# Phase 1 of a transformer layer with a written instruction order on every engine, and ten identity products ahead of the first weights

**Profiler page.** How to read it: one execution, slowest core, us unless ns; L and a number is a source line. 1 busy time by engine, 2 the same in 40 slices (tenths; PEclk the granted TensorE clock), 3 DMA queues, 4 the chain that set the end, 5 groups by cost and what they waited for, 6 DMA issues and landing times.

```text
span 210.6 us, 4581 instructions
## 1 busy us (share of the span) xinstructions
PE 184.5 (88%) x1434; PEld 141.0 (67%) x1434; DVE 139.3 (66%) x410; ACT 113.9 (54%) x295; POOL 143.4 (68%) x284
## 2 busy tenths in 40 slices
PE   0487889999999999999997877699759999999994
PEld 0334557788777788777786754134537899999993
DVE  0508777877668776774777444565336998888872
ACT  2204446786686876678765660055304666566651
POOL 2538597958898886877559691950027999996570
PEclk9999999999999999999999995579999999999999
DMA  5379927999960000000000000000000001110122
GB/s 149 71 213 368 338 68 247 340 372 321 376 159 3 0 2 3 2 3 2 0 3 0 2 3 0 0 3 0 3 0 0 2 29 48 51 53 34 42 78 75
DMA packets 19657, 18.23 MB, mean 87 GB/s; under 512 B 1273, under 2 KB 15442, under 8 KB 19634
## 3 DMA queue, kind: packets, MB, share of 16 engines
q1 hardware_dynamic: 18802, 17.29, 26.2%
q10 hardware_dynamic: 832, 0.66, 1.1%
HBM read 15.84 MB, written 2.10 MB: 85 GB/s over the span
## 4 chain that ended last, share of the span: by engine, by line
PE 73%; POOL 7%; DVE 5%; SPq 4%; issue 4%; ACT 3%; DMA 2%; DVEq 0%; POOLq 0%
PE ps L895 12%; PE ps L1106 7%; PE ps L954 6%; PE ps L1072 5%; PE ps L1015 4%; SPq L257 4%; PE ps L925 4%; PE ps L941 3%; PE ps L1096 3%; PE ps L903 3%; PE ps L979 3%; PE ps L1081 3%; PE ps L1089 3%; DMA X<-in_L_attn_x_dram 2%; PE ps L916 2%
## 5 line engine op out<-in xcount | busy, mean ns | idle before, releaser
L895 PE MATMUL ps<-Wproj,xnT 128*128 128x512 f32 x64 | 33.2, 643 | 2.7 <-DVE ex L702 1.1
L442 POOL TENSOR_TENSOR pr<-ft,rsm 128x256 f32<-128x256 f32 x32 | 19.4, 632 | 7.0 <-DVE rsm L822 7.0
L435 POOL TENSOR_TENSOR xnT<-xn,head 128x256 f32<-128x256 f32 x16 | 12.0, 755 | 16.6 <-DVE xn L801 16.4
L895 PEld LDWEIGHTS ps<-Wproj,xnT 128*128 128x128 f32 x64 | 11.3, 197 | 12.2 <-issue 9.6
L954 PE MATMUL ps<-XN2T,Ad 128*128 128x256 f32 x64 | 17.8, 400 | 0.0
L1106 PE MATMUL ps<-sq,prT 128*128 128x128 f32 x128 | 16.8, 275 | 0.0
L1072 PE MATMUL ps<-sq,XN2T 128*128 128x256 f32 x64 | 16.6, 381 | 0.0
L365 POOL TENSOR_SCALAR xn<-X,nm,rs 128x127 f32<-128x127 f32 x32 | 14.8, 473 | 1.3
L727 DVE BATCH_NORM_STATS2 st<-X 128x6 f32<-128x128 f32 x32 | 7.6, 280 | 12.1 <-DMA X<-in_L_attn_x_dram 12.1
L1106 PEld LDWEIGHTS ps<-sq,prT 128*128 128x128 f32 x128 | 15.5, 192 | 0.0
L373 POOL TENSOR_SCALAR xn<-X,nm,rs 128x127 f32<-128x127 f32 x32 | 15.0, 478 | 0.5 <-POOL aoT L334 0.2
(11 more groups left out here) (169 smaller groups left out, 531.2 us busy)
## 6 DMA issues: line engine op xcount, KB each, us to landing
W1s<-in_L_ffn_e_W_dram SPq DMA_DIRECT2D x4, 1024.0 KB, 8.4
Wgs<-in_L_ffn_e_Wg_dram SPq DMA_DIRECT2D x4, 1024.0 KB, 8.2
W2s<-in_L_ffn_e_W_dram SPq DMA_DIRECT2D x16, 256.0 KB, 8.2
out_dram<-V2s SPq DMA_DIRECT2D x16, 128.0 KB, 1.7
X<-in_L_attn_x_dram SPq DMA_DIRECT2D x3, 512.0 KB, 6.8
X<-in_L_attn_x_dram ACTq DMA_DIRECT2D x1, 384.0 KB, 3.9
X<-in_L_attn_x_dram ACTq DMA_DIRECT2D x1, 128.0 KB, 2.5
W<-in_L_ffn_e_b_dram SPq DMA_DIRECT2D x3, 32.0 KB, 1.9
```

Of the source, the lines that this page charges most:

```text
L435: pool.tensor_tensor(heads(BDk[:, k, :], S), under(kT[:, :, b], H), over(head8[:, :], S), ALU.mult).then_inc(bdk_ok, 1)
L442: last = pool.tensor_tensor(heads(at[:, k, j * HS:(j + 1) * HS], S), heads(ep[:, k, j * HS:(j + 1) * HS], S), over(rsm[:, k, j * H:(j + 1) ...
L895: last = pe.matmul(ps[:, j, :], xnT[:, k, j * P:(j + 1) * P], Wproj[:, :], start=True, stop=True)
```

**Timings so far.**

| | us |
|---|---|
| median of 3 runs | 212.34 (211.64 to 212.54) |
| profiled execution, its own time | 212.29 |
| its span, first to last instruction | 210.6 |
| PE busy | 184.5 (88%) |
| POOL busy | 143.4 (68%) |
| DVE busy | 139.3 (66%) |
| ACT busy | 113.9 (54%) |

**Reference program.**

```
x = x + attention(layernorm(x))     # linear attention, 16 heads of 8, with features exp(proj - 0.5 |q|^2)
    q, k, v = x @ W.T + b
    q', k' = exp(q/sqrt(8) @ R - 0.5 |q/sqrt(8)|^2), the same for k
    kv = sum over rows of k' v;   out = q' kv / (sum(q') + 1e-8);   out @ Wo.T + bo
x = x + ffn(layernorm(x))
    o = slots + softmax attention of 16 slot queries over the 256 rows
    o = o + expert(layernorm(o))    # slot e goes through its own expert e: two 128x512 matrices and one 512x128
    out = softmax attention of the 256 rows over the 16 slots
```

**Modification.** Phase 1 loses its `step(t)` functions. Each piece becomes a function of its block (`project(b)`, `key_sums(b)`, `turn_xn2(b)`, ...), and every engine gets one long written list of calls, each engine its own, from the set-up to the end of the last block. The pieces compute what they did. What differs besides the order:

- PE does ten 128x128 products of the identity with itself into a free bank (`warm_up`), seven ahead of the transpose of the biases and three behind it.
- The transfer of Rrep, and that of blocks 4 to 7, are started by ACT instead of SP.
- A piece of several waits now has all of them ahead (`turn_qz` does L962 and L973 together and waits for kvm as well as qz).
- The wait for the slot weights (`su_act` 2), which stood ahead of a whole step on PE, moves to the first `scores` and `slot_values`.
- `post` is cut in two, the reciprocals and selectors (`slot_weights_of_sums`) and the head masks (`slot_heads`), with semaphores of their own; `rest_of_parts` and `experts_masks` move to earlier places in POOL's list; `part1_all` and `part1` on ACT become one piece; the products of `slots_start` move to the end of PE's list (`slots_residual`).

Core of the diff:

```diff
-            load(sp, w_attn, (W[:, AQ, :], a_Wq), (W[:, AK, :], a_Wk), row(BQ, a_bq), row(BK, a_bk), row(BV, a_bv),
-                 (Rrep[:, :], R.unsqueeze(0).broadcast_to([H, DH, DH])))
+            load(sp, w_attn, (W[:, AQ, :], a_Wq), (W[:, AK, :], a_Wk), row(BQ, a_bq), row(BK, a_bk), row(BV, a_bv))
...
-            for g in range(1, 4):
+            for g in (2, 3):
...
-            load(sc, w_attn, (W[:, AV, :], a_Wv), (W[:, AO, :], a_Wo))
+            load(sc, w_attn, (Rrep[:, :], R.unsqueeze(0).broadcast_to([H, DH, DH])), (W[:, AV, :], a_Wv),
+                 (W[:, AO, :], a_Wo))
             sc.dma_start(X[:, 1:4, :], x_rows[:, 1:4, :]).then_inc(x_in[4], 16)
+            sc.dma_start(X[:, 4:8, :], x_rows[:, 4:8, :]).then_inc(x_in[1], 16)
...
+            rstd1(0); apply1(0); rstd1(1); apply1(1); rstd1(3); rstd1(5); apply1(2); slot_rows(); apply1(3)
+            rstd1(7); scale_features(0); other_masks(); add_bias(0); apply1(4); add_bias(1); add_bias(2)
+            scale_features(1); add_bias(3); rstd2(0); apply2(0); scale_features(2); apply1(5); apply1(6); rstd2(1)
...
+            def warm_up(n):
+
+                pe.wait_ge(ident_ok, 1)
+                for _ in range(n):
+                    pe.matmul(ps[:, 6, 0:P], ident[:, :], ident[:, :], start=True, stop=True)
...
+            warm_up(7); turn_biases(); warm_up(3)
+            turn_weights(); feature_weights(); turn_xn(0); project(0); turn_xn(1); turn_xn(2)
+            turn_slot_weights(); project(1); key_sums(0); slot_queries(); turn_xn(3); key_values(0); turn_qz(0)
+            project(2); attention_out(0); key_sums(1); key_values(1); score_weights(); turn_qz(1); project(3)
...
+            key_values(13); turn_xn(15); slot_values(11); turn_qz(13); project(15); slots(9); turn_pr(11)
+            attention_out(13); key_sums(14); turn_xn2(12); slots(10); key_values(14); scores(12); turn_qz(14)
+            slot_values(12); slots(11); attention_out(14); key_sums(15); turn_xn2(13); turn_pr(12); key_values(15)
```

More of the change, by code:

```diff
@@ new lines, in exp_scores, with squares @@
+            def exp_scores(b):
+                k = b % 2
+                wait(sc, nmax_ok, b + 1)
+                wait(sc, tp_ok, b - 1)
+                for hf in range(2):
+                    last = sc.activation(pr[:, k, hf, :], ps[:, 4, hf * NT:(hf + 1) * NT], ACT.Exp,
+                                         bias=nmax[:, k, hf:hf + 1], accum_out=psm[:, b, hf:hf + 1])
+                last.then_inc(pr_ok, 1)
+            def squares(b):
+                wait(sc, proj_ok, b + 1)
+                wait(sc, ss_ok, b - 1)
+                sc.activation(sq[:, b % 2], ps[:, 0:2, 0:2 * P], ACT.Square).then_inc(sq_ok, 1)
@@ L640, in post @@
                 wait(ve, pvr_ok, end)
+                wait(ve, pvs_ok, g)
                 ve.tensor_tensor(pvm[:, 0:n, :].rearrange("p n (l s) -> p n l s", s=S),
@@ new lines, in slots @@
+            def slots(b):
+                k = b % 2
+                wait(pe, prT_ok, b + 1)
+                wait(pe, v2_ok, b + 1)
+                wait(pe, pvr_ok, b)
+                wait(pe, ao_ok, turned["sums"])
+                turned["pv"] += 1
+                for j in range(2):
+                    for r in range(EG):
+                        last = pe.matmul(ps[r * Q:(r + 1) * Q, 7, 0:EG * S], V2s[:, k, j, r * Q:(r + 1) * Q],
+                                         prT[:, k, j, r * EG * S:(r + 1) * EG * S], start=(j == 0), stop=(j == 1))
+                last.then_inc(pv_ok, 1)
@@ new lines, in scores, with turn_qz @@
+            def scores(b):
+                if b == 0:
+                    pe.wait_ge(su_act, 2)
+                wait(pe, xn2T_ok, b + 1)
+                wait(pe, pr_ok, b)
+                for hf in range(2):
+                    last = pe.matmul(ps[:, 4, hf * NT:(hf + 1) * NT], Ad[:, hf * P:(hf + 1) * P],
+                                     XN2T[:, b, :], start=True, stop=True)
+                last.then_inc(s_ok, 1)
+            def turn_qz(b):
+                k = b % 2
+                wait(pe, qz_ok, b + 1)
+                wait(pe, kvm_ok, b + 1)
+                wait(pe, prT_ok, turned["pr"])
+                wait(pe, qm_ok, b)
+                turned["qz"] += 1
+                for j in range(2):
+                    pe.transpose(ps[:, 5, j * P:(j + 1) * P], qz[:, k, j * P:(j + 1) * P], ident[:, :])
+                pe.matmul(ps[:, 5, NT:NT + P], kvm[:, k, :], WoT[:, :], start=True, stop=True).then_inc(mbp_ok, 1)
```

738 lines of the change are left out of this document (372 added, 366 removed).

**Outcome.** New time over old: 0.970, so faster.

The median is 205.71 us (205.35 to 206.34, 4 runs) for 212.34 us; the ratio is 0.970, with an interval of 0.966 to 0.973. The forecast was 207.3 us, range 203.2 to 210.4. The profiled execution of the changed kernel took 205.35 us with a span of 203.8 us, so 1.55 us lie around it.

What follows compares the result with a forecast made beforehand. PE was taken to bound the full steps, leaving gains only at phase 1's two ends. Span 210.6 - 2.7 + 0.5 - 2.8 = 205.6, with 1.69 around it 207.3 us; range 203.2 to 210.4.

Steps and rivals of the forecast that it cites:

- The start: Up to the sixth projection: earlier weights and a shorter fill bring it to 37.3 instead of 40.03, -2.7 us.
- Blocks 1 to 3 are issued 0.67 us later than before, behind Rrep, so they land near 6.8: Start, input transfer: landing near 6.8 us, statistics ready near 8.0, where POOL's 15.8 us list begins.
- rival E: Start: weights land no earlier than 6.36, sharing transfer engines with blocks 4 to 7; first projection 10.9, time 208.3; chance 0.12.
- From there the fill is set by POOL's list, not by PE: Start, after the first projection: 15.8 us of POOL entries put the fourth projection at 25.0 instead of 28.78.
- The full steps: Phase 1's full steps: same PE work per step in another order, +0.5 us for all ten, bounds 0 and 7.
- So a better order can't shorten that stretch: Full steps, 40 to 104.2 us: PE is always busy with the same work, so reordering wins nothing there.
- The end: Last four blocks: earlier residual (-1.1), POOL piece moved away (-0.8), earlier selector (-0.9); together -2.8 us.
- The POOL term: End: PE's transposes of normalised rows no longer wait 0.77 us for POOL, whose bias piece moved to the full steps; -0.8.
- A: Start and middle: the clock comes earlier and stays, -1.3 and -3; 203.0 us with both, 204.3 to 206 with one; chance 0.2.
- B: The two ends of phase 1: only one of them is won, 209.5 to 210.1 us; chance 0.13.
- C: Full steps: PE starves at `turn_qz` waiting for DVE's kvm, some 0.6 us a step, time 214.0; chance 0.06.
- D: Whole kernel: no change within 0.5%, or a late transfer of blocks 4 to 7 eats the start; 211.5 to 213; chance 0.07.

Runs made afterwards that it cites:

- the masks alone: Changed kernel, slot query's products in two halves, with repeated rows and other masks moved behind block 0's normalisation on POOL: 204.88 us, ratio 0.963.
- the masks with block 2's normalisation and the squares: The masks alone, plus block 2's normalisation ahead of 1/std of blocks 4 and 5, block 0's squares ahead of block 1's copy: 203.53 us, ratio 0.956.
- the split: Changed kernel with the four slot query products in two halves, ahead of and behind the transposes of the last exponentials: 205.02 us, ratio 0.963.

**Why the prediction was right, point by point.**

**The sum.** Faster by 3.1% with 2.4% forecast. The span is 1.8 us below the forecast's 205.6: +1.4 at the start, -2.6 in the full steps, +0.1 at the end, -0.8 in the middle. So the total is closer than its terms, by luck: two misses of opposite sign cancel in part. The median, 205.71, lies just below the 205.8 to 208.8 given for the likeliest case alone.

**The start, -2.7 forecast, -1.26 measured.** The weights (5.4; 5.32), the first projection (9.9; 9.84) and the slow 3.75 held. Two steps failed. One is "Blocks 1 to 3 are issued 0.67 us later than before, behind Rrep, so they land near 6.8": they landed at 9.17, and POOL's list began at 10.28 instead of 8.0. The prediction had weighed such sharing for the weights only (rival E). The Trainium skill ("Trainium Kernel Development and Optimization", Key Constraints) says that queues of different engines share the transfer engines. Both transfers here were started by ACT, so the runs show sharing among the transfers of one engine, 7.87 without and 9.17 with the 512 KB beside blocks 1 to 3; no run here sets two engines' transfers against each other. The weights, ahead of the rest, did not pay (5.09 without the 512 KB, 5.21 with it). Of the other 1.8 us to 6.09, 0.9 is the later issue (3.06 for 2.20); what Rrep and the two weights ahead cost was not taken apart.

The other is "From there the fill is set by POOL's list, not by PE". From POOL's start to the fourth projection it took 27.06 - 10.28 = 16.8 us, for the 15.8 + 1.2 = 17.0 of the forecast, but that this fits is luck: POOL holds PE until 15.78, and from the second projection to the fourth PE's listed waits are 0.48 us for DVE's kvm and 0.37 for ACT's gT, none for POOL. PE's own list fills that stretch, with a second projection of 3.05 us for 1.95.

The runs agree that POOL's list bounds the fill only in part: the masks alone gave nothing, the masks with block 2's normalisation and the squares 1.35 to 1.5 us, and then DVE's exponents stood in the way.

**The full steps, +0.5 forecast, -2.08 measured.** The step "So a better order can't shorten that stretch" failed, and so did its reason, that PE's work is the same. The 60.34 us are no chance: all seven other profiled executions with PE's steps in this order have 60.34 or 60.35. Two things lie in the 2.08. One is an account: ten sums over rows (L916) lay between the sixth and sixteenth projections before, eight (L996) now; one moved to either side. One takes 0.36 us and 0.1 more on each side of it (the piece ahead of it 0.54 for 0.44, the one behind it 0.55 for 0.45), so 2 x 0.56 = 1.12. This is an estimate. The rest, 0.96 us or 0.1 a step, fits the short waits behind ACT's copies. From start to start in the same two traces, the scores take 0.87 us for 0.945 in nine of the ten steps (-0.69 in all) and the projection 1.72 for 1.79 in six (-0.48); with the 1.12 that makes 2.29, so the new order costs some 0.2 elsewhere. Shown by experiment is the projection's part, 0.055 us a step; that the scores' part is a wait on the copy was only read.

For like work the start thus gained 1.26 + 0.56 = 1.8 us and the end 2.66 + 0.56 = 3.2.

**The end, -2.8 forecast, -2.66 measured.** The residual and the selector went as walked. The POOL term, -0.8, was mis-sized: the transposes of block 14 still wait 0.32 us for POOL (109.98) instead of 0.77, and those of block 15, which had no such wait, now wait 0.68 (114.50). With block 13's 0.56 before, the waits for POOL fell from 1.33 to 1.00. All of PE's listed waits between the projection of block 15 and the middle fell from 4.56 us to 2.66, but for like work 3.2 were gained; 1.3 is not accounted for. The price named for the slot query's products, "on the path for about 0.6 us beyond DVE's piece", was shown by the split: 22.97 to 22.41. The 22.97 hangs on the clock as well: in the kernel without the ten products, with the same lists here, the granted clock fell to 0.63 already from 120 to 122 us, the products of the slot query took 2.07 us for 1.15, and the stretch 23.84 (98.65 to 122.49).

**The middle, 0 forecast, -0.8 measured.** The first product takes 1.21 us for 2.07 and the first 32 expert products start 6.19 us behind it for 7.05, and take 6.05 for 5.72. The granted clock falls there as before to the lower of its two levels (1.2 GHz), but in this execution later against the work: its mean is 1.00 from 120 to 122 us, 0.73 from 122 to 124 and 0.50 behind, with the first product at 122.0, where before it was 0.50 from 126 on, with the first product at 128.08. That is not shown to be the change's doing. In the kernel without the ten products the first product of the middle reads

```profile
122.49 2.08 PE L1111 MATMUL ps<-W,aoT 128*128 128x128 f32 x8
```

and 82.5 us lie behind its start, as before the change. Of the eight profiled executions with PE's steps in this order five have 2.08 us there, three 1.16 to 1.73. So the -0.8 is that of one execution, and luck in the sum.

**The rivals.** A: the products don't shorten the first projection here, and the time without them is the same in two pairs of three; right in mechanism in three executions of seven, wrong in price. The Trainium skill ("TensorE: Matmul & The Clock Gate", What's actually happening) has activity release the clock; these three executions agree, the other four don't. B, C, D did not come: no wait of PE is listed in the full steps, for kvm and qz or anything else. E: its condition failed (5.32, not 6.36), its mechanism came at the next transfer of ACT.

**What to carry to other kernels.**

A stretch in which an engine is busy all of the time can still hold short waits in each step: set the start of each weight load against the end of the copy that it needs, and against the pass time of the products before it. When a transfer moves to another queue, ask which neighbour it will slow and what list of work begins with that neighbour, not only whether the transfer itself comes in time. And when stages are compared by marks, count the pieces between them first: work that moves across a mark looks like a gain.

**What the hardware showed that was not expected.**

The first projection takes either 1.95 or 3.75 us with the same start: 3.75 in the execution of the change, 1.95 in that with the slot query split, whose lists differ at the end only. In the profiled execution of the change the products before it are slow too (6 in 1.65 us, where the runs with a fast first projection have 0.94 in two cases of three; the run with the masks alone has 0.94 too, and 3.75 for its first projection), yet the granted clock reads full there (1.00 from 4 to 8 us) and in the projection. Windows of the changed kernel:

```profile
8.00:12.00 4.00, 3.44 (x9) 2.03 (x9) 2.76 (x19) 1.49 (x5) 1.62 (x5) 1.00 0.49 148
12.00:16.00 4.00, 2.15 (x6) 0.70 (x6) 2.18 (x11) 0.87 (x2) 4.00 (x10) 1.00 0.83 261
16.00:20.00 4.00, 4.00 (x14) 2.24 (x13) 2.48 (x11) 1.36 (x3) 3.58 (x8) 0.64 1.07 377
```

So in the first 16 us here the granted clock of the profile does not tell the pace of PE; the duration of a known product does. The run with the masks alone has the same 3.75 us with 0.58 from 8 to 12 us. From 16 us on it does tell: behind PE's wait of 1.85 us the mean is 0.64, and the second projection takes 3.05 us.

The landing of the attention weights varies from execution to execution with the same transfers: 4.78 to 5.85 us in seven of eight, 7.09 in the other, where the kernels with the old transfers have 6.36 to 6.64. The spread is more than the 1.04 us that the change moved it.
